# Two attention stages and a mixture of experts: copies and powers moved off GpSimd, scores on 64 rows, slots moved four tiles at a time

## The diff under test

- `to_send` is filled by ScalarE instead of GpSimd, and `slot4` by VectorE instead of GpSimd.
- The power for the reciprocal deviation is taken for two tiles at once; its inputs and outputs have four buffers. Lags grow: the scatter comes one step later, the first norm of layer 1 one step later.
- `q_sb` holds both halves without zeros. Each score matmul reads 64 rows of it and of `k_sb`, and the four of a tile come one after the other; the order of TensorE's step changes.
- The shared experts' result is added to `x_all` by VectorE in its own stage, and is not stored to and loaded from DRAM.
- All paddings are written from SyncE, ahead of the wait for the table. The load of wd is issued at the start of `prepare_phase`.
- Slots are moved for four tiles at once in 16 groups: the choice marks (kept in `bias`) times `tile_row`, a max per tile, one addition. The old way compared with an iota, one tile per group, in 64 groups.

```diff
 def body0(s):   # GpSimd, layer 0
-    if lag(s, ln_lag):
-        power(s)
+    second = lag(s, ln_lag) and (s.k - ln_lag) % 2 == 1
+    if second and not s.within(sent.first, sent.last):
+        power(s, n_xn2)
...
-        nc.gpsimd.tensor_copy(to_send[:, s.k % 4, :], at_tile(xn2_all, s.back(SEND))).then_inc(staged.sem, 1)
         pool.wait_ge(staged.sem, staged.count(s))
         pool.wait_ge(slotted.sem, slotted.count(s))
         for j in range(K):
+            if j == K // 2 and second:
+                power(s, n_xn2)
             pool.indirect_dma_start(...)
...
 def body1(s):   # GpSimd, layer 1
-        nc.gpsimd.tensor_copy(slot4[:, s.k % 4, :], at_tile(M["slots"], s))\
-            .then_inc(slot_ready.sem, 1)
...
 def scores(s):  # TensorE
+    for r in range(2):
+        half = slice(64 * r, 64 * r + 64)
         for c in range(2):
             mm = pe.matmul(score_ps[64 * c:64 * c + 64, b, r, :],
-                           q_sb[:, b ^ 1, r, 64 * c:64 * c + 64], k_sb[:, b ^ 1, c, :, :],
+                           q_sb[half, b ^ 1, 64 * c:64 * c + 64], k_sb[half, b ^ 1, c, :, :],
                            start=(layer == 1), stop=False, skip_group_check=True)
...
 def body(s):    # TensorE
-    for r in range(2):
-        if lag(s, z + 2):
-            scores(s, r)
-        if lag(s, z + 3):
-            turn_probs(s, r)
+    if lag(s, z + 2):
+        scores(s)
+    if lag(s, z + 3):
+        turn_probs(s, 0)
     if s.within(turned_ps.first, turned_ps.last):
         turn(s)
+    if lag(s, z + 3):
+        turn_probs(s, 1)
...
 # ScalarE, layer 0
+    nc.scalar.activation(to_send[:, s.k % 4, :], at_tile(xn2_all, s.back(SEND)), ACT.Copy)\
+        .then_inc(staged.sem, 1)
...
 # VectorE, layer 0: the next tile's first norm is made one step ahead
-    if lag(s, z):
+    ahead = s.back(-1) if layer == 0 else s
+    if lag(ahead, z):
+        norm_first(ahead)
...
 # prepare_phase
+    for half in range(2):
+        act.dma_start(M["wd"][I * half:I * half + I, :, :], A["wd"]).then_inc(M["wd_in"], 16)
...
+    pad_regions(nc, sp, mybir.EngineType.SP, pad_row, M, padded, 0, E)
     sp.wait_ge(tab_out, 32)
...
-    pad_regions(nc, sp, mybir.EngineType.SP, pad_row, M, padded, 0, E // 2)
...
 # shared_phase, VectorE
+    nc.vector.scalar_tensor_tensor(out=x4, in0=y_ps[:, b, :, :], scalar=M["tanh_g"][:, 2:3], in1=x4,
+                                   op0=ALU.mult, op1=ALU.add).then_inc(y_c.sem, 1)
...
 # expert_phase, VectorE: move_slots, now only in the first 16 groups
-    v.tensor_tensor(pick_hot[:, :, :], iota, hot_of_pick, ALU.is_equal)
-    v.tensor_tensor(pick_hot[:, :, :], pick_hot[:, :, :], M["shift"]..., ALU.mult)
-    v.tensor_reduce(by[:, :], pick_hot[:, :, :], AX_X, ALU.add)
-    v.tensor_tensor(slots_of, slots_of, by[:, :], ALU.add)
+    v.tensor_tensor(chosen_row[:, :, :], M["bias"][:, four, :], M["tile_row"]..., ALU.mult)
+    for u in range(4):
+        ins = v.max(row_of[:, u, :], chosen_row[:, u, :])
+    v.scalar_tensor_tensor(out=slots_of, in0=row_of[:, :, 0:K], scalar=float(-P), in1=slots_of,
+                           op0=ALU.add, op1=ALU.add)
```

More of the change, by code:

```diff
@@ L125, in count, with __init__ @@
         return step.back(self.first).div(U, self.per, j)
+class Pairs:
+    def __init__(self, sem, first, pairs):
+        self.sem, self.first, self.pairs = sem, first, pairs
+    def count(self, step):
+        if step.const:
+            q = (step.s - self.first) // 2
+            return 0 if q < 0 else min(q + 1, self.pairs)
+        assert step.lo + step.k >= self.first
+        return step.back(self.first).div(2, 1, 1)
 class Slots:
@@ L336, in _, with power @@
         def _(pool):
-            def power(s):
+            def power(s, used):
+                lo = (s.k - ln_lag) % 4 - 1
                 pool.wait_ge(ln_chain.sem, ln_chain.count(s))
-                nc.gpsimd.tensor_tensor(rstd[:, s.k % 2, :], var_eps[:, s.k % 2, :], M["minus_half"][:, 0:1],
+                pool.wait_ge(used.sem, used.count(s.back(2)))
+                nc.gpsimd.tensor_tensor(rstd[:, lo:lo + 2, :], var_eps[:, lo:lo + 2, :],
+                                        M["minus_half"][:, 0:1].unsqueeze(1).to_broadcast([P, 2, 1]),
                                         ALU.pow).then_inc(rstd_ready.sem, 1)
             def body0(s):
-                if lag(s, ln_lag):
-                    power(s)
+                second = lag(s, ln_lag) and (s.k - ln_lag) % 2 == 1
+                if second and not s.within(sent.first, sent.last):
+                    power(s, n_xn2)
                 if s.within(sent.first, sent.last):
@@ L360, in body1 @@
             def body1(s):
-                if lag(s, ln_lag + 1):
-                    power(s.back(1))
+                if lag(s, ln_lag + 1) and (s.k - ln_lag) % 2 == 0:
+                    power(s.back(1), n_xn)
                 if lag(s, 0):
-                    pool.wait_ge(gathered.at(s.back(4)), gathered.count(s.back(4)))
-                    nc.gpsimd.tensor_copy(slot4[:, s.k % 4, :], at_tile(M["slots"], s))\
-                        .then_inc(slot_ready.sem, 1)
                     pool.wait_ge(x_ready.sem, x_ready.count(s.back(1)))
@@ L387, in _, with scores @@
         def _(pe):
-            def scores(s, r):
+            def scores(s):
                 b = s.k % 2
@@ L392, in scores @@
                 pe.wait_ge(k_ready.sem, k_ready.count(s.back(1)))
[L393 to L399, removed]
-                    own_wait(pe, idle_e)
-                for c in range(2):
-                    mm = pe.matmul(score_ps[64 * c:64 * c + 64, b, r, :],
-                                   q_sb[:, b ^ 1, r, 64 * c:64 * c + 64], k_sb[:, b ^ 1, c, :, :],
-                                   start=(layer == 1), stop=False, skip_group_check=True)
-                mm.then_inc(scored.sem, 1)
+                if layer == 1:
+                    pe.wait_ge(exp_ready.sem, exp_ready.count(s.back(2)))
+                for r in range(2):
+                    if layer == 0:
+                        pe.wait_ge(exp_ready.sem, exp_ready.count(s.back(2), r + 1))
+                        pad = at_tile(bias, s.back(z + 2))
+                        pe.matmul(score_ps[:, b, r, :], ident_b[:, :],
+                                  pad.unsqueeze(1).to_broadcast([P, HH, S]), start=True, stop=False,
+                                  skip_group_check=True)
+                if layer == 1:
+                    own_wait(pe, idle_e)
+                for r in range(2):
+                    half = slice(64 * r, 64 * r + 64)
+                    for c in range(2):
+                        mm = pe.matmul(score_ps[64 * c:64 * c + 64, b, r, :],
+                                       q_sb[half, b ^ 1, 64 * c:64 * c + 64], k_sb[half, b ^ 1, c, :, :],
+                                       start=(layer == 1), stop=False, skip_group_check=True)
+                    mm.then_inc(scored.sem, 1)
             def shift(s):
@@ L422, in turn @@
                     mm = pe.transpose(a_ps[:, 128:256], o_sb[:, (s.k - 1) % 2, :], ident)
-                if layer == 0 and lag(s, z + 5):
+                if layer == 0 and lag(s, NORM):
                     pe.wait_ge(n_xn2.sem, n_xn2.count(s))
@@ L453, in places, with of, values @@
             def places(s, half):
-                lo = 2 * half
-                pe.matmul(POS, M["tri_b"][:, :], chosen[:, lo:lo + 2, :].rearrange("p u e -> p (u e)"),
+                lo, four = 2 * half, s.back(PLACE + half)
+                def of(first, n):
+                    t = four.mul(1, first)
+                    return chosen[:, bass.ds(t, n), :]
+                pe.matmul(POS, M["tri_b"][:, :], of(lo, 2).rearrange("p u e -> p (u e)"),
                           start=True, stop=False, skip_group_check=True)
                 for u in range(lo):
-                    pe.matmul(POS, M["ones_b"][:, :], chosen[:, u, :].unsqueeze(1).to_broadcast([P, 2, E]),
+                    pe.matmul(POS, M["ones_b"][:, :], of(u, 1).to_broadcast([P, 2, E]),
                               start=False, stop=False, skip_group_check=True)
-                pe.matmul(POS[:, E:2 * E], M["ones_b"][:, :], chosen[:, lo, :], start=False, stop=False,
-                          skip_group_check=True)
+                pe.matmul(POS[:, E:2 * E], M["ones_b"][:, :], of(lo, 1).rearrange("p u e -> p (u e)"),
+                          start=False, stop=False, skip_group_check=True)
                 return pe.matmul(POS, M["ones_b"][:, :], seen[:, :].unsqueeze(1).to_broadcast([P, 2, E]),
                                  start=False, stop=True, skip_group_check=True)
+            def values(s, half):
+                pe.wait_ge(pt_sb.sem, pt_sb.count(s, half + 1))
+                for g in range(4 * half, 4 * half + 4):
+                    for c in range(2):
+                        mm = pe.matmul(PV[64 * c:64 * c + 64, 18 * g:18 * g + 18],
+                                       probs_t[:, (s.k) % 2, g, 64 * c:64 * c + 64],
```

(84 more changed lines are left out.)

171 lines of the change are left out of this document (68 added, 103 removed).

## What the kernel has to compute

```python
def layernorm(x): ...                 # (x - mean) / sqrt(var + 1e-5)
# x: 8192 tokens x 128;  ctx: 128 sequences x 64 x 128;  16 heads of 8
x = x + tanh(g_xattn[0]) * attention0(layernorm(x), ctx, mask)      # masked softmax, w_o behind it
# mixture of experts: 64 experts, 8 groups of which 4 stay, top 6
scores  = sigmoid(xn @ gate_w.T) + gate_bias
topk_w, topk_i = top_k(scores * group_mask, 6);  topk_w /= topk_w.sum() + 1e-8
shared  = silu(xn @ sg_w.T) * (xn @ su_w.T) @ sd_w.T
routed  = sum_k topk_w[k] * expert[topk_i[k]](xn)                   # 128 -> 64 -> 128 each
x = x + tanh(g_ffn[0]) * (shared + routed)
x = x + tanh(g_xattn[1]) * attention1(layernorm(x), ctx)            # with biases, no mask, no w_o
x = x + tanh(g_ffn[1]) * fp4_ffn(x)                                 # 128 -> 352 -> 128, quantised
```

## The kernel as it stood

| what | before |
|---|---|
| median of three runs | 1972.24 us |
| profiled execution, its span | 1969.8 us, 1968.1 us |
| PE, DVE, ACT, POOL busy over the span | 78%, 71%, 42%, 58% |
| first attention, 300 to 450 us: PE, DVE, ACT, POOL busy | 136.31, 110.65, 74.94, 110.28 us, granted clock 0.89 |
| second attention, 1300 to 1500 us: the same | 168.34, 141.79, 86.57, 146.54 us, granted clock 0.85 |
| GpSimd, copies to the send buffer of two tiles in a row start at | 302.98 and 312.07 us |
| GpSimd, starts of two scatters in a row | 305.51 and 306.77 us |
| GpSimd, slot copies of two tiles in a row start at | 1300.54 and 1309.54 us |
| GpSimd, power for one tile (L340) | 128 of 582 ns |
| scores on TensorE (L402), 128 rows by 64 columns | four matmuls in 1.08 us at a full clock |
| paddings: 32 from SyncE; 32 from ScalarE | 649.73 us for 23.91 us; 687.02 us for 22.12 us |
| the last late row is issued by GpSimd at | 704.36 us |
| the load of wd is issued at | 712.20 us |

### Profiler output for the unedited kernel

How to read it: one execution, slowest core, us unless ns; L and a number is a source line. 1 busy time by engine, 2 the same in 40 slices (tenths; PEclk the granted TensorE clock), 3 DMA queues, 4 the chain that set the end, 5 groups by cost and what they waited for, 6 DMA issues and landing times. The chain is left out here.

```text
span 1968.1 us, 46206 instructions
## 1 busy us (share of the span) xinstructions
PE 1527.5 (78%) x11754; PEld 1026.5 (52%) x11755; DVE 1398.6 (71%) x4346; ACT 830.9 (42%) x1925; POOL 1141.8 (58%) x1327
## 2 busy tenths in 40 slices
PE   3998988998883708888997388888888788566666
PEld 1655555555552408778997144444444444355454
DVE  5687767777776118999444567767676767899997
ACT  1654544545441304445554144444444445333332
POOL 2037777777776721111111777777777773588885
PEclk9998988889995959999999588888888889799998
DMA  4411121211112664555665222222222221000000
GB/s 162 106 34 59 58 59 56 60 56 58 58 50 105 213 165 144 166 163 167 186 193 160 62 69 68 64 68 65 68 65 67 65 68 35 4 17 16 13 16 22
DMA packets 249277, 163.88 MB, mean 83 GB/s; under 512 B 95489, under 2 KB 234114, under 8 KB 248322
## 3 DMA queue, kind: packets, MB, share of 16 engines
q1 hardware_dynamic: 137714, 55.63, 10.4%
q0 software_dynamic: 28160, 57.73, 9.8%
q10 hardware_dynamic: 83344, 49.81, 8.7%
HBM read 91.75 MB, written 71.31 MB: 83 GB/s over the span
## 5 line engine op out<-in xcount | busy, mean ns | idle before, releaser
L371 POOL DMA_INDIRECT rows<-rows_out,slot x384 | 371.7, 968 | 150.0 <-issue 100.1
L356 POOL DMA_INDIRECT rows_in<-to_send,slot x324 | 317.0, 978 | 128.3 <-issue 83.3
L402 PE MATMUL score_ps<-k_sb,q_sb 128*64 128x512 f32 x1024 | 308.6, 685 | 0.0
L632 DVE SCALAR_TENSOR_TENSOR x_all<-rows,weights,x_all 128x128 f32 (+1 forms) x384 | 133.1, 347 | 157.6 <-DMA rows<-rows_out,slot 148.0
L435 PEld LDWEIGHTS pt_ps<-const_sb,probs 128*128 128x128 f32 x1024 | 113.4, 147 | 233.8 <-issue 229.6
L1215 POOL DMA_DIRECT2D xin<-rows_in x112 | 59.9, 535 | 293.7 <-issue 263.1
L810 DVE TENSOR_REDUCE neg_max<-score_ps 128x8 bf16<-128x512 f32 x256 | 171.2, 685 | 30.7 <-PE score_ps L402 30.6
L584 ACT ACTIVATE probs<-score_ps 128x512 f32<-128x512 f32 x256 | 142.7, 595 | 88.3 <-PE score_ps L412 86.6
L435 PE MATMUL pt_ps<-const_sb,probs 128*128 128x128 f32 x1024 | 177.3, 298 | 2.1 <-ACT probs_t L554 1.6
L481 PE MATMUL b_ps<-v_sb,probs_t 128*64 128x18 f32 x4096 | 161.2, 217 | 1.3 <-ACT probs_t L557 0.2
L481 PEld LDWEIGHTS b_ps<-v_sb,probs_t 128*64 128x64 f32 x4096 | 142.2, 143 | 30.1 <-issue 21.8
(11 more groups left out here) (238 smaller groups left out, 3510.3 us busy)
## 6 DMA issues: line engine op xcount, KB each, us to landing
rows_out<-yout ACTq DMA_DIRECT2D x112, 256.0 KB, 2.7
xin<-rows_in SPq DMA_DIRECT2D x336, 64.0 KB, 2.0
cx<-in_ctx SPq DMA_DIRECT2D x256, 64.0 KB, 2.0
xin<-rows_in POOLq DMA_DIRECT2D x112, 64.0 KB, 2.2
rows<-rows_out,slot POOLq DMA_INDIRECT x384
rows_in<-to_send,slot POOLq DMA_INDIRECT x324, 2.2
x_all<-in_x SPq DMA_DIRECT2D x4, 1024.0 KB, 9.9
rows_in<-zeros ACTq DMA_DIRECT2D x4, 1024.0 KB, 5.8
```

The source lines that it names most:

```text
L356: pool.indirect_dma_start(M["rows_in"][:, :], bass.IndirectOffsetOnAxis(ap=slot[:, s.k % 4, j:j + 1], axis=0), to_send[:, s.k % 4, :], Non ...
L371: pool.indirect_dma_start(rows[:, s.k % 2, j, :], None, M["rows_out"][:, :], bass.IndirectOffsetOnAxis(ap=slot4[:, s.k % 4, j:j + 1], axis ...
L402: mm = pe.matmul(score_ps[64 * c:64 * c + 64, b, r, :], q_sb[:, b ^ 1, r, 64 * c:64 * c + 64], k_sb[:, b ^ 1, c, :, :], start=(layer == 1) ...
L632: v.scalar_tensor_tensor(out=xt, in0=rows[:, b, n - 1, :], scalar=at_tile(M["weights"], t)[:, n - 1:n], in1=xt, op0=ALU.mult, op1=ALU.add) ...
```

## Timing with the edit

Run time went down by 6.1%.

The changed kernel takes 1852.78 us, the median of four runs (1849.97 to 1854.52), beside 1971.74 us for the kernel before on the same chip. The ratio is 0.9394 (95% interval 0.9382 to 0.9405): 119 us faster. The profiled execution has a span of 1848.3 us, 119.8 us less than before.

The account below looks back on a forecast made before the run. GpSimd was taken to bound both attention stages. Gains of 55 + 54 + 10 + 20 + 20 less 12 us for lags gave 147 us, so 1825 us, taken as 1830 us because some waits come back; range 1795 to 1875 us.

Parts of the forecast that it names:

- the scatters: First attention stage: with the copy on ScalarE and paired powers, a tile falls from 9.1 to about 7.95 us, 55 us.
- the gathers: Second attention stage: without slot copy, its wait and half the power, 8.8 to about 7.95 us over 63 tiles, 54 us.
- the shorter scores: TensorE in attention: two heads' 64-row halves run together, about 1 us per tile, counting only in the first dozen tiles, 10 us.
- The expert stage: Slots moved in 16 groups instead of 64, so 48 groups gain 0.41 us each (3.12 to 2.71 us): 20 us.
- GpSimd should stay the limit: Attention stages: GpSimd still sets the pace after the change, at about 7.95 us per tile.
- The halved powers: GpSimd in both attention stages: one power serves two tiles, counted as 0.3 us per tile in the first.
- The gap ahead of the expert stage: Late rows to first expert tile: wd loaded earlier and paddings moved to SyncE, 20 us less.
- ScalarE's late paddings: Between the stages: ScalarE's paddings until 709 us, with wd's load then competing, delay the first expert tile to 737 us.
- SyncE's paddings: Ahead of the expert stage: SyncE's 64 paddings at 0.75 us each end before the late rows.
- The longer lags: Attention stages: longer lags cost two steps, about 12 us for the added drain.

## Review

### Why the prediction was right, and where it was not

**The main cause.** GpSimd set the pace of both attention stages, and the change took work and waits from it: of the 119 us gained, 79 us lie in the scatters (32.5 us) and the gathers (46.1 us). With only its two copies put back into the changed kernel it took 1911.4 us instead of 1852.8 us. With only these two copies taken out of the kernel before it took 1897.8 us instead of 1971.3 us. So the copies are worth 59 to 74 us from either side, and TensorE's shorter scores are not needed for them. A copy cost more than its own time: 0.28 us and 0.18 us of work, and 0.86 and 0.82 us until the DMA behind it could start on it.

**The direction and the size.** A gain of 142 us was forecast (1830 us, range 1795 to 1875 us), and 119 us came. The stages that gain were named rightly, but three terms were too big: the scatters (55 us forecast, 32.5 us measured), the gathers (54 and 46.1 us) and the shorter scores (10 us, worth 3 us when put back). The expert stage and the gap ahead of it brought 4.8 us more than forecast, which hid a part of that.

**The scatters: the term that was mis-sized.** A tile was forecast to fall from 9.1 to 7.95 us, 55 us in all (for 50 tiles; it is 54). It fell to 8.47 us, 32.5 us. The step that failed was "GpSimd should stay the limit". Once in four tiles VectorE has its routing step, with a reciprocal of 1.75 us in it, and TensorE waits 1.37 us for the keys that VectorE makes. Behind this wait TensorE ran for several microseconds at the lower clock (four projection instructions in 1.06 us, 0.61 us at full clock), so the next scores and with them the next tile's variance came late, and GpSimd stood idle for 2.2 us ahead of the power. Two runs take this apart. With three quarters of the reciprocal left out (other experts are then chosen), the tile took 8.13 us and the kernel 1834.1 us. With 128-row scores and the whole reciprocal, five groups of four tiles ran at the full clock and took 32.3 us each, with at most 0.28 us of waiting; groups of the same run in which the clock fell behind the routing step took 33.9 us, like the changed kernel's 34.0 us. So of the 2.2 us by which four tiles missed the forecast (4 x 7.95 = 31.8 us), about 1.6 us is the lower clock, which came behind VectorE's long step; that is an estimate from these groups.

**The halved powers.** One power per two tiles was counted as 0.3 us per tile, and that held: the power takes 0.73 us and 0.20 us pass behind it, where 0.30 us would pass between two DMAs anyway, so (0.93 - 0.30) / 2 = 0.32 us. But this is the small part of the gain. With the copies back on GpSimd and the powers still paired, a tile took 8.94 and 8.73 us, only 0.15 and 0.16 us less than before. In the first attention, the kernel before with only the copies moved needed 451.6 us for its scatters, less than the 456.3 us of the full change, so there all the rest of the change together brought nothing.

**The gathers.** 8.8 to 7.95 us per tile was forecast, 54 us; measured are 8.90 to 8.16 us, 46 us. Six DMAs at 1.26 us and 0.32 us for the power are 7.9 us; the rest is waiting for the variance, 11.1 us in the 300 us from 1150 us on, 0.3 us per tile. Whether TensorE's low clock in this stage (0.77) adds to that wait stays open.

**The 64-row scores.** It was forecast that matmuls on the two halves of the rows would run together, worth 1 us of TensorE per tile, and that this counts only in the ramp, the stretch up to the first scatter, for 10 us. The first part held: the eight instructions of a tile's four score matmuls took 1.09 us, against 1.94 us with 128 rows. The Trainium skill, page "TensorEngine Tiling (Array Packing)", section "Key Properties", says that tiles of the array work independently of each other, and these two times agree with it. The 10 us came and went: with 128 rows put back the first scatter came 10.7 us later, but the scatters then took 8.7 us less, since TensorE's clock fell less often behind the routing step (granted clock 0.97 against 0.90 between 200 and 500 us; the five groups at the full clock, at 1.6 us each, are 8 us of it), and the gathers kept their pace (8.17 and 8.16 us per tile). The kernel took 1856.0 us, only 3 us more.

**The expert stage.** 20 us was forecast from 48 groups of expert tiles at 2.71 instead of 3.12 us; 23.5 us came. The main operations that move the slots fell from 102.5 us of VectorE's time to 13.8 us, and even the groups that still move slots are faster than before (796 matmul instructions in the 100 us from 700 us on, against 705). This was read from the traces and not run alone.

**The gap ahead of the expert stage.** From the last late row to the first expert tile 20 us less was forecast and 21.3 us less came, but half of the reason was wrong. The gap was put down to ScalarE's late paddings (rows of zeros) and to the load of the expert weights wd beside the first tiles. With wd loaded late again, and all paddings still on SyncE, the kernel took 1875.4 us and the gap was 32.3 us, as long as before the change (31.9 us). Moving the paddings gave nothing: from the end of the late rows to VectorE's first instruction of the expert stage it is 6.9 us before the change and 6.8 us after. SyncE's paddings also took 1.0 us each, not 0.75 us as forecast, and ended only 2.5 us before the late rows. This too was wd's load, now beside them: with wd late they took 0.72 us each.

**The longer lags.** 12 us was forecast for two steps. In the second attention the drain, from the last gather to the last stage, grew by 7.1 us. In the first, the ramp with one step more was still 5.4 us shorter, where 10 - 6 = 4 us was forecast.

**A part without a term.** The shared experts' result no longer goes through DRAM; the forecast gave this nothing, and no run took it back alone. The stretch in which these experts run, from the end of the scatters in the loop to the end of the late rows, kept its length (85.2 and 85.6 us).

### What to carry to other kernels

Where an engine that issues indirect DMAs has no idle time but issue gaps, count its small copies with the wait behind each, and move them to engines with room. Then ask which engine is late in its heaviest step, not in its mean: VectorE was busy for 238 of 300 us here and still held up the others once in four tiles. Follow such a delay through TensorE, whose clock can fall behind the wait and make it longer. A large load issued at a stage's start can delay the stage's first small loads, here by 22 us; look for an earlier stage that has room for it.

### What the runs showed of the hardware that was not expected

- TensorE, with shorter scores and so less to do, was granted less clock: 0.77 against 0.91 in the second attention at the same pace per tile, and its busy time stayed the same (243.2 and 243.8 us of 300 us). In the last stage, whose code is the same in both, the window of 1600 to 1750 us also shows 0.82 against 0.89, while the stage's length hardly differed (277.9 and 276.2 us). Why the clock fell there too was not found.
- One kernel can run the same code at either clock in one execution: with 128-row scores, TensorE's wait of 1.27 us for the keys was followed by the lower clock in some groups of four tiles and by the full one in others, 33.9 against 32.3 us. What decides between them was not found.
- A power on GpSimd for 128x2 values took 0.73 us and for 128x1 values 0.58 us.
- 64 zero-row DMAs issued by SyncE took 63.94 us, 1.0 us each, with wd's load in the same stretch, and 46.04 us, 0.72 us each, in the run with wd loaded late. In the kernel before, 32 of them took 23.91 us, 0.75 us each.
